# Three rings of groups in one turn of the engine loops, in a graph network kernel

### Which function is being tuned?

```python
x = x + L0(relu(layernorm(x)))   # weighted means over the edges, both directions
x = x + L1(relu(layernorm(x)))   # graph convolution, then 64 experts, top 2, batch norm
x = x + L2(relu(layernorm(x)))   # 4 layers of attention by angle
x = x + L3(relu(layernorm(x)))   # 3 layers of graph attention, 4 heads

# one layer of L2
h_norm = h * rsqrt(sum(h * h) + eps)
logits = beta * sum(h_norm[src] * h_norm[dst])
ex     = exp(logits - segment_max(logits, dst)[dst])
alpha  = ex / segment_sum(ex, dst)[dst]
h      = relu(segment_sum(alpha * h[src], dst))
```

### What does the change do?

Only `pipeline` changes, and so the programs of all five engines in the ten passes and in the expert stage. One turn of the loop now holds three rings. The rings that are left over are written out straight ahead of the loop.

```diff
+TURN = 3
+
 def pipeline(eng, step, drain, total=NG, numbers=None, ring=U, lead=1):
     whole = total // ring
-    for i in range(lead):
+    turns = (whole - lead) // TURN
+
+    def once(i):
         if numbers:
             numbers.load(i)
         for j in range(ring):
             step(i, j)
-    with eng.Fori(lead, whole) as i:
-        if numbers:
-            numbers.load(i)
-        for j in range(ring):
-            step(i, j)
+
+    for i in range(whole - turns * TURN):
+        once(i)
+    with eng.Fori(0, turns) as n:
+        for m in range(TURN):
+            once(n * TURN + (whole - turns * TURN + m))
     for n in range(total % ring + drain):
         if numbers and n % ring == 0:
             numbers.load(whole + n // ring)
```

### What did one profiled run look like?

The page is one execution under the profiler, slowest core; times in us unless marked ns, Lnnn a source line. Parts: engine busy times, 40 slices in busy tenths (PEclk is TensorE's granted clock), DMA queues, the critical chain, the costliest instruction groups (busy, mean ns, idle before and its releaser), DMA issues. The chain is left out here.

```text
span 9203.8 us, 150276 instructions
## 1 busy us (share of the span) xinstructions
PE 6088.5 (66%) x33521; PEld 4913.6 (53%) x33705; DVE 5087.5 (55%) x14096; ACT 3006.0 (33%) x7479; POOL 5440.5 (59%) x5522
## 2 busy tenths in 40 slices
PE   0004435544553891888788788788768878887886
PEld 0003335543333781777677577577646656665664
DVE  7003334442114124666666666666668868886887
ACT  0001100000001221444344344344346646664664
POOL 1777777756771112666566566566446747764774
PEclk9997777766766995999899899899889989998998
DMA  2401114443351991345344533534433343343334
GB/s 97 138 2 42 47 42 101 98 73 98 100 95 29 334 369 51 96 96 90 93 95 95 91 95 94 89 93 94 70 84 92 92 71 94 94 90 74 93 92 71
DMA packets 615459, 886.70 MB, mean 96 GB/s; under 512 B 286113, under 2 KB 423843, under 8 KB 614090
## 3 DMA queue, kind: packets, MB, share of 16 engines
q0 software_dynamic: 241344, 609.84, 30.1%
q1 hardware_dynamic: 374026, 275.99, 9.8%
HBM read 757.80 MB, written 134.33 MB: 97 GB/s over the span
## 5 line engine op out<-in xcount | busy, mean ns | idle before, releaser
L1642 POOL DMA_INDIRECT hs<-tab_agnn,rec x1952 | 1888.6, 968 | 959.3 <-issue 535.6
L2081 POOL DMA_INDIRECT hs<-tab_gat,rec x1464 | 1540.3, 1052 | 696.4 <-issue 414.4
L1707 DVE CUSTOM_DVE_ANT_0 prod<-psG,hs 128x256 f32<-128x256 f32 x1952 | 834.2, 481 | 657.6 <-DMA hs<-tab_agnn,rec 459.2
L1770 PE MATMUL psG<-HN,ohT 128*128 x3904 | 1004.1, 400 | 31.7 <-DVE lg L1707 26.5
L1787 PE MATMUL psV<-hs,pr 128*128 128x258 f32 x3904 | 1016.9, 408 | 0.0
L2113 DVE TENSOR_REDUCE mt<-psL 128x2 f32<-128x1024 f32 x732 | 866.8, 1218 | 218.2 <-PE psL L2230 140.7
L1724 ACT ACTIVATE prT<-cand,mn 128x512 f32<-128x512 f32 x488 | 352.4, 722 | 1543.3 <-DVE mn L1668 1538.7
L1787 PEld LDWEIGHTS psV<-hs,pr 128*128 128x128 f32 x3904 | 761.5, 205 | 101.4
L1770 PEld LDWEIGHTS psG<-HN,ohT 128*128 128x128 f32 x3904 | 720.6, 196 | 145.8 <-DVE lg L1707 46.5
L2246 PE MATMUL psV<-msg,oh 128*128 128x260 f32 x2928 | 780.0, 414 | 0.6 <-DVE msg L2155 0.6
L692 PE MATMUL psT<-ident,oh 128*128 128x128 f32 x488 | 108.7, 363 | 998.9 <-DVE oh L658 998.9
(11 more groups left out here) (323 smaller groups left out, 12431.3 us busy)
## 6 DMA issues: line engine op xcount, KB each, us to landing
w<-in_L_gnn_w SPq DMA_DIRECT2D x224, 512.0 KB, 6.0
fwd_d<-acc SPq DMA_DIRECT2D x10, 3172.0 KB
fw<-fwd_d SPq DMA_DIRECT2D x122, 260.0 KB, 2.8
hs<-tab_agnn,rec POOLq DMA_INDIRECT x1952
hs<-tab_gat,rec POOLq DMA_INDIRECT x1464
rec<-rec_d SPq DMA_DIRECT2D x1220, 8.0 KB, 1.7
b<-in_L_gnn_b SPq DMA_DIRECT2D x113, 128.0 KB, 6.4
x<-xbuf SPq DMA_DIRECT2D x112, 128.0 KB, 5.9
```

The source lines that it names most:

```text
L1642: nc.gpsimd.indirect_dma_start(out=hs[:, j, g, :], out_offset=None, in_=k.tab_agnn, in_offset=bass.IndirectOffsetOnAxis(ap=rec[:, j, g, 0: ...
L1707: ins = V.tensor_tensor_reduce(prod[:, h2, g, :], psG[:, bank(j2, half), m, :], hs[:, j2, g, 0:D], hs[:, j2, g, D:D + 1], 0.0, ALU.mult, A ...
L1770: mm = nc.tensor.matmul(psG[:, bank(j1, half), m, :], ohT[:, j1 % 2, 2 * half + m, :], pick(HN, b, slice(None)).rearrange("p a c -> p (a c ...
L2081: nc.gpsimd.indirect_dma_start(out=hs[:, j, g, :], out_offset=None, in_=k.tab_gat, in_offset=bass.IndirectOffsetOnAxis(ap=rec[:, j, g, 0:1 ...
```

### What were the times without the change?

| | us |
|---|---|
| median of 3 runs | 9200.64 |
| lowest and highest | 9196.25, 9202.77 |
| the profiled execution, its own time | 9205.48 |
| its span in the trace | 9203.8 |
| PE busy | 6088.5 (66%) |
| PEld busy | 4913.6 (53%) |
| DVE busy | 5087.5 (55%) |
| POOL busy | 5440.5 (59%) |
| ACT busy | 3006.0 (33%) |

### What was expected?

It took each pass, where the change acts, as bound by the coupled chain of DVE and PE, POOL's gathers close behind. 144 jumps at 0.35 us gave 50 us, so 9150 us, range 9080 to 9255 us.

### Faster or slower?

About level: a run takes 0.34% more time than it did.

The changed kernel takes 9230.55 us (median of 10 runs, 9226.15 to 9243.69) beside 9201.7 us for the kernel before on the same chip (10 runs). The ratio is 1.0034, with a 95% interval of 1.0024 to 1.0043: it is slower by about 29 us.

The account below looks back on a forecast made before the run.

Parts of the forecast that it names:

- 144 jumps back removed: Whole kernel: 12 in each of four layers by angle, 13 in each of six other passes, 18 in the expert stage.
- each turn's halt stops the coupled chain: Attention by angle: once a ring DVE stands 3.12 us and PE 2.63 us behind it, on the path setting the end.
- only the jump goes and the load of the block numbers stays: Attention by angle: the change removes only the jump in the halt; the load still comes ahead of every ring.
- a removed jump saves 0.35 us: DVE's rows by angle: a jump costs 0.35 us if computed addresses are part of the difference; 144 jumps give 50 us.
- The bound of 0.95 us: DVE's rows by angle: a jump costs 0.95 us at most, which over 144 jumps is 137 us.
- the jumps that are left cost what they did: All loops: the 50 us counted only removed jumps; a dearer price for those left stood only in the slower case.
- the rival: Seven layers: loop start fetched anew, 3.44 us at five jumps each, 120 us less 50, about 9270 us; slower: chance 0.28.
- the jumps ahead of the layers by angle count too: Three earlier passes and expert stage: 13 jumps removed in each pass and 18 in the stage, counted at 0.35 us each.
- the waits for gathers: Earlier passes: they wait for gathers much of the time, so part of the gain may vanish; no size given.
- fewer jumps would show in full: Whole kernel: 144 jumps at 0.35 us taken as 50 us off the time, though part might vanish.

### Why was the prediction wrong?

The prediction was 9150 us, faster by 50 us: 144 jumps back removed at 0.35 us of VectorE's halt each. The kernel is slower by 29 us. The main cause is that VectorE's loop body by angle grew from 186 to 541 instructions, and a jump back over it costs 3.6 us instead of 0.7 us. The loss is VectorE's: with three rings a turn on VectorE and one on all other engines the kernel was 58 us slower, with VectorE and ScalarE put back to one ring and the other three engines at three it was no slower at all (ratio 1.0002, 0.9993 to 1.0012).

- **That each turn's halt stops the coupled chain: right.** VectorE stands for its own program, TensorE waits for it (6.31 us at the first jump of the changed kernel), and GpSimd for TensorE (6.02 us). Over rings 3 to 18 of the four layers by angle, 64 in all, the distance between rings followed the mean halt: 3.14 us and 34.14 us before, 3.54 us and 34.53 us after.
- **That only the jump goes and the load of the block numbers stays: right.** VectorE still stands 2.42 us at each ring by angle without a jump.
- **That a removed jump saves 0.35 us: too low.** It saves 0.7 us (3.12 less 2.42). The 0.35 us came from comparing the loop's second turn with its first, but the first turn carries something of its own: the loop's entry still shows 2.83 us in the changed kernel. The bound of 0.95 us held.
- **That the jumps that are left cost what they did: this step failed.** The forecast of 50 us won counted the jumps that go and left the others as they were; it gave their new price only to the rival. The changed kernel has 20 of them in the same 64 rings, each in a ring 2.92 us longer than before (58 us), against 44 rings shorter by 0.77 us (34 us). Instructions brought in rose from 0.87 MB to 4.98 MB, and a loop of two rings a turn, with more such jumps over a shorter body, was slower still, 9296.7 us.
- **That the jumps ahead of the layers by angle count too: not seen.** Of the 144 jumps removed, 57 were counted in the three passes ahead of the experts and in the expert stage. There a jump that is left stays cheap (0.5 us on VectorE over 255 instructions), and yet nothing is won: all that ends 4.8 us later in the trace. The forecast had named the waits for gathers as a reason why this part might vanish.
- **The rival has the mechanism that the runs bear out, its price too high.** It said that the start of a body three times as long might have to be fetched anew at each jump that is left; it took 3.44 us more per jump in seven layers and came to 9270 us. By angle a ring with a jump is 2.9 us longer than before, in the graph attention VectorE's halt at a jump is 3.1 to 3.6 or 4.9 to 5.2 us in turn, where it was 0.4 or 2.3 us, and the rings without a jump gave back twice what was assumed.
- **That fewer jumps would show in full: not so either.** With nine rings a turn VectorE's halts by angle were 31.3 us shorter in all than before, but these layers only 6.0 us: its waits for gathered rows grew by 86.3 us and those for TensorE's results (`psG`) shrank by only 37.0 us. What a shorter halt gives back differs from kernel to kernel. A ring without a jump was 0.77 us shorter for a halt shorter by 0.72 us with three rings on all engines, 0.46 us with three on VectorE alone, and 0.27 us for 0.68 us with nine.

What stays open: with three rings on all engines the loss is half of that with three on VectorE alone (29 us and 58 us), and adding TensorE or ScalarE to VectorE gives 43 and 42 us. The other engines' longer loops thus soften what VectorE's halts cost (the halts themselves stay at 267 to 268 us in all by angle), and the traces show it in VectorE's waits for gathered rows and for TensorE's `psG` (602.6 us by angle with all engines, 641.1 us with VectorE alone), but not why. That the loop's start is fetched anew is inferred from the lengths at which the price appears and from the megabytes on the instruction queues; no row shows a single fetch beside a single halt. Length alone doesn't decide either: on VectorE a body of 355 instructions jumped back for 0.5 us, one of 352 for 3.0 us.

### What carries over to other kernels?

Before a loop body is made longer to save jumps, count the instructions per turn on each engine, waits on semaphores and register instructions included. Here up to 285 (254 on ScalarE) a jump cost 0.4 to 0.7 us on VectorE and ScalarE, from 345 on 2.7 us or more with one exception. Either keep the body below that step, or leave so few jumps that their price doesn't matter; just above it was the worst place tried (two rings a turn: 90 us slower). Look at what a turn's halt is made of first: most of this one (2.42 of 3.12 us) was there without any jump, at the load of the block numbers, and unrolling left it in place.

### What did the runs show of the hardware?

- The price of a jump back has a step in the length of the body: VectorE 0.7 us at 186 instructions, 0.5 us at 255, 0.5 us at 285, 2.7 us at 345, 3.0 us at 352, 3.5 us at 364, 3.6 us at 541, 3.9 us at 1,603, but 0.5 us at 355 in another pass. ScalarE paid 0.4 us at 254 and over 3 us at 378. TensorE paid 0.5 us at 1,363 and 4.2 us at 4,075.
- Megabytes of instructions are no measure of lost time by themselves: q8, TensorE's queue, went from 0.28 to 1.44 MB with three rings a turn on TensorE, GpSimd and SyncE, and the kernel took the same time.
- VectorE's halts where there is no jump don't grow with the length of the code: by angle they are 2.42 us with two and three rings a turn and 2.46 us on average with nine (2.40 to 2.43 us, and 2.76 us at one ring of each turn), though with nine 10.09 MB of instructions are brought in. The queues of instructions with nine rings (packets, MB, share):

```profile
q8 instruction: 317, 5.19, 0.2%
q14 instruction: 598, 4.90, 0.2%
```

- In the graph attention VectorE's halts alternate from ring to ring, 2.29 and 0.42 us in the kernel before. This was not followed up.
